# Layer 0 of a two-layer kernel: zeros stored in pieces, expert weights loaded as steps, and a new step order

### Which function is being tuned?

```python
# layer 0, attention: chunks of 64 tokens, 16 heads of 16
q, k, v = rmsnorm(x @ Wq), rmsnorm(x @ Wk), rmsnorm(x @ Wv)
g, gt = x @ Wg, log_sigmoid(x @ Wgt) / 16
bc = cumsum(gt within a chunk); decay = exp(bc_i - bc_j), lower triangle
o = (q k^T * decay) v + (q exp(bc)) S        # S: state, updated chunk by chunk
out = (silu(g) * rmsnorm(o)) @ Wo
# layer 0, experts: E = 8, hidden 128, two per token
scale[t, e] = softmax(x @ gate_w), top 2 kept
y = sum_e (silu(xs_e @ w1[e]) * (xs_e @ w3[e])) @ w2[e],   xs_e = scale[:, e] * x
```

### What does the change do?

The zero fill of a sorted buffer becomes ten steps (`zf`) of up to four tiles, and the loads of the expert weights, of Wo and of the routing token become eight steps (`wl`, with w2 in two halves), so that the order can place each by itself. All of `L0_ORDER` is given new ranks, of which a few rows are shown. What is computed is the same.

```diff
@@ L0_ORDER @@
-    "x_ld": [0, 27, 62, 112, 277, 390, 470, 630],
+    "x_ld": [0, 19, 89, 191, 235, 376, 667, 859],
+    "zf": [109, 119, 12, 29, 7, 20, 1, 10, 27, 9, 111, 114, 58, 78, 69, 50, 67, 62, 47, 63],
+    "wl": [13, 21, 71, 54, 41, 35, 2, 93],
...
-    "xt": [28, 26, 66, 69, 137, 141, 299, 279, 570, 551, 583, 506, 771, 768, 925, 924],
+    "xt": [22, 18, 90, 92, 194, 190, 237, 234, 380, 375, 774, 781, 876, 863, 933, 939],
...
-    "rst": [65, 198, 367, 579, 658, 918, 1133, 1751],
+    "rst": [100, 178, 372, 670, 801, 960, 1254, 1750],
...
-    "rld": [80, 79, 118, 101, 228, 222, 264, 255, 374, 381, 442, 460, 604, 598, 749, 715, 892, 836, 1009, 1092, 1212,
+    "rld": [168, 174, 208, 215, 247, 273, 303, 350, 461, 434, 560, 512, 694, 699, 727, 748, 919, 887, 1222, 1145,
...
-    "sc": [123, 115, 175, 217, 322, 302, 411, 445, 559, 531, 723, 677, 851, 792, 971, 1052, 1175, 1259, 1449, 1595,
+    "sc": [205, 246, 278, 302, 419, 385, 529, 474, 572, 584, 669, 720, 889, 823, 1185, 1110, 1262, 1390, 1643, 1629,
...
@@ layer0, SyncE @@
-                    for c, name in enumerate(("L0_ffn_w1", "L0_ffn_w3")):
-                        for k in range(ND):
-                            loads.append(("up_in", WX[:, :, k, c * HID:(c + 1) * HID],
-                                          w[name][:, k * P:(k + 1) * P, :].rearrange("e p n -> p e n")))
-                    loads += [
-                        ("up_in", WX[:, :, 2], w["L0_ffn_w2"].rearrange("e p n -> p e n")),
-                        ("wo_in", Wo[:], w["L0_attn_Wo"].rearrange(rows, p=P)),
-                        ("tok_in", tok[:],
...
+                def later_weights(i):
+                    if i < 2 * ND:
+                        c, k = divmod(i, ND)
+                        name = ("L0_ffn_w1", "L0_ffn_w3")[c]
+                        sem, dst = "up_in", WX[:, :, k, c * HID:(c + 1) * HID]
+                        src = w[name][:, k * P:(k + 1) * P, :].rearrange("e p n -> p e n")
+                    elif i < 2 * ND + 2:
+                        half = slice((i - 2 * ND) * E // 2, (i - 2 * ND + 1) * E // 2)
...
+                    sp.dma_start(dst, src).then_inc(over[sem], 16)
...
-                def zero_fill(half):
+                def zero_fill(g, i):
                     sp.wait_ge(s["consts"], 1)
-                    sp.dma_start(scr["sorted"][half][:].rearrange("(j p) d -> p j d", p=P), mid(zrow[:], MT)) \
-                      .then_inc(over[f"zero_in{half}"], 16)
+                    first, last = i * ZF, min((i + 1) * ZF, MT)
+                    sp.dma_start(scr["sorted"][g][first * P:last * P].rearrange("(j p) d -> p j d", p=P),
+                                 mid(zrow[:], last - first)).then_inc(over[f"zero_in{g}"], 16)
...
                         x_ld(b)
                         if b == 0:
                             weights()
-                        elif b < 3:
-                            zero_fill(b - 1)
+                    elif what == "wl":
+                        later_weights(b)
+                    elif what == "zf":
+                        zero_fill(b, i)
...
@@ layer0, GpSimd @@
-                        pool.wait_ge(over[f"zero_in{g}"], 16)
+                        pool.wait_ge(over[f"zero_in{g}"], 16 * ((MT + ZF - 1) // ZF))
```

More of the change, by code:

```diff
@@ L87 @@
 L0_ORDER = {
-    "x_ld": [0, 27, 62, 112, 277, 390, 470, 630],
[6 rows of a table removed]
-    "agg": [20, 46, 91, 212, 320, 447, 513, 684],
[4 rows of a table removed]
-    "xtv": [29, 74, 158, 287, 580, 516, 773, 926],
-    "xta": [30, 73, 146, 306, 577, 594, 782, 928],
[3 rows of a table removed]
-    "smc": [33, 119, 184, 376, 611, 788, 837, 941],
[11 rows of a table removed]
-    "src": [57, 195, 362, 572, 655, 916, 1121, 1746],
[5 rows of a table removed]
-    "rst": [65, 198, 367, 579, 658, 918, 1133, 1751],
-    "qs": [67, 102, 77, 116, 223, 244, 292, 303, 433, 483, 613, 510, 667, 719, 789, 852, 947, 949, 1090, 1135, 1622,
-        1674, 1802, 1829, 2172, 2456, 2442, 2467, 2510, 2548, 2678, 2699],
@@ L126 @@
[L126 to L129, removed]
[3 rows of a table removed]
-    "qsc": [76, 120, 171, 221, 291, 304, 432, 485, 601, 512, 652, 713, 790, 826, 962, 961, 1088, 1139, 1627, 1469,
-        1815, 1827, 2150, 2269, 2366, 2466, 2507, 2549, 2625, 2594, 2765, 2791],
@@ L135 @@
-    "qtc": [78, 113, 153, 154, 293, 254, 337, 317, 523, 527, 612, 556, 764, 762, 907, 934, 1144, 1168, 1205, 1286,
-        1673, 1716, 1976, 1984, 2440, 2464, 2455, 2483, 2710, 2707, 2746, 2735],
-    "rld": [80, 79, 118, 101, 228, 222, 264, 255, 374, 381, 442, 460, 604, 598, 749, 715, 892, 836, 1009, 1092, 1212,
[7 rows of a table removed]
-    "ktc": [98, 114, 152, 142, 215, 259, 331, 315, 550, 467, 608, 548, 841, 744, 895, 849, 1162, 1241, 1251, 1575,
[44 rows of a table removed]
-    "ogt": [340, 338, 343, 336, 425, 496, 543, 582, 797, 806, 798, 812, 1765, 1805, 1854, 1864, 2262, 2036, 2175,
-        2128, 2606, 2563, 2517, 2485, 2674, 2688, 2689, 2709, 2836, 2847, 2860, 2863],
@@ L192 @@
-    "ogc": [347, 344, 348, 342, 437, 504, 567, 596, 825, 828, 821, 850, 1773, 1817, 1862, 1869, 2268, 2041, 2182,
[12 rows of a table removed]
-    "sca": [542, 533, 505, 515, 599, 593, 615, 575, 644, 631, 654, 659, 708, 692, 746, 701, 745, 736, 779, 752, 772,
[54 rows of a table removed]
-    "yst": [1007, 1005, 996, 1037, 1084, 1079, 1087, 1109, 1174, 1179, 1163, 1206, 1269, 1263, 1252, 1287, 1332,
[4 rows of a table removed]
-    "gad": [1654, 1760, 1667, 1690, 1836, 1955, 1732, 1848, 1712, 1719, 1660, 1785, 1930, 1910, 2076, 1981, 1678,
[11 rows of a table removed]
-    "xns": [1892, 1863, 2049, 1900, 2020, 2109, 2081, 2073, 2097, 2152, 2158, 2155, 2184, 2203, 2209, 2207, 2647,
[4 rows of a table removed]
+    "x_ld": [0, 19, 89, 191, 235, 376, 667, 859],
[4 rows of a table added]
@@ new lines @@
+    "agg": [8, 55, 177, 223, 301, 476, 714, 901],
[4 rows of a table added]
+    "xtv": [23, 95, 197, 239, 384, 789, 869, 943],
+    "xta": [24, 97, 198, 242, 387, 783, 885, 940],
[6 rows of a table added]
+    "vgc": [60, 38, 64, 33, 158, 171, 192, 203, 421, 513, 524, 508, 629, 734, 715, 758, 846, 862, 866, 877, 1650,
[4 rows of a table added]
+    "smc": [44, 117, 206, 248, 634, 815, 910, 973],
[16 rows of a table added]
+    "src": [96, 176, 368, 664, 796, 954, 1092, 1748],
+    "qt": [99, 118, 269, 261, 339, 307, 423, 389, 559, 546, 577, 592, 777, 785, 983, 959, 1196, 1120, 1272, 1402,
+        1696, 1667, 2392, 2032, 2448, 2409, 2476, 2502, 2656, 2731, 2720, 2771],
@@ new lines @@
+    "rst": [100, 178, 372, 670, 801, 960, 1254, 1750],
[5 rows of a table added]
+    "qtc": [115, 130, 274, 268, 346, 312, 428, 430, 567, 553, 604, 609, 839, 811, 996, 968, 1205, 1129, 1295, 1410,
+        1707, 1700, 2400, 2038, 2455, 2414, 2487, 2508, 2664, 2741, 2744, 2777],
+    "qst": [116, 122, 212, 259, 338, 322, 492, 452, 544, 535, 640, 700, 922, 893, 1155, 1093, 1281, 1311, 1720, 1688,
+        2066, 2053, 2257, 2297, 2469, 2484, 2608, 2564, 2697, 2733, 2798, 2833],
+    "ktc": [120, 141, 216, 267, 378, 381, 440, 400, 563, 575, 624, 607, 883, 798, 935, 938, 1238, 1157, 1312, 1465,
+        1710, 1714, 2072, 2076, 2464, 2491, 2489, 2509, 2658, 2762, 2759, 2784],
@@ new lines @@
+    "qsc": [123, 128, 214, 266, 351, 326, 501, 457, 549, 547, 660, 722, 930, 903, 1161, 1105, 1292, 1322, 1727, 1692,
[15 rows of a table added]
+    "rld": [168, 174, 208, 215, 247, 273, 303, 350, 461, 434, 560, 512, 694, 699, 727, 748, 919, 887, 1222, 1145,
[35 rows of a table added]
+    "ogt": [340, 365, 431, 395, 632, 618, 764, 770, 1003, 1007, 1062, 1076, 1896, 1835, 1968, 1857, 2322, 2362, 2460,
[6 rows of a table added]
+    "sca": [373, 441, 424, 386, 455, 490, 481, 448, 509, 526, 533, 514, 596, 580, 630, 569, 681, 626, 696, 617, 725,
+        672, 754, 704, 769, 732, 803, 761, 837, 812, 855, 831, 1132, 1116, 1094, 1108, 1189, 1180, 1220, 1204, 1247,
+        1301, 1286, 1271, 1317, 1361, 1380, 1371, 1400, 1430, 1447, 1460, 1480, 1527, 1504, 1547, 1534, 1587, 1576,
+        1593, 1614, 1638, 1630, 1646],
@@ L282 @@
+    "ogc": [391, 410, 437, 425, 636, 627, 873, 776, 1012, 1015, 1068, 1085, 1903, 1839, 1987, 1869, 2327, 2369, 2467,
[55 rows of a table added]
+    "yst": [955, 967, 1025, 1020, 1027, 1043, 1107, 1101, 1104, 1111, 1187, 1175, 1184, 1202, 1265, 1268, 1257, 1293,
[4 rows of a table added]
+    "gad": [1716, 1689, 1647, 1656, 1884, 1684, 1959, 1867, 1670, 1664, 1703, 1765, 2041, 1901, 2065, 1983, 1752,
[11 rows of a table added]
+    "xns": [1874, 1849, 1877, 1890, 1992, 1969, 2128, 2162, 2098, 2104, 2178, 2197, 2334, 2390, 2430, 2235, 2654,
[4 rows of a table added]
 }
@@ L309 @@
 MTR = (MT + 1) // 2
-GROUPED = {"pf", "n", "rg", "xr", "sx", "sca", "ld", "tt", "tc", "up", "si", "hd", "ht", "hc", "dn", "yc", "yst", "gad"}
+ZF = 4
+GROUPED = {"pf", "zf", "n", "rg", "xr", "sx", "sca", "ld", "tt", "tc", "up", "si", "hd", "ht", "hc", "dn", "yc", "yst", "gad"}
 WX_ROW = 3 * D
```

(23 more changed lines are left out.)

### What does the profiler show before the change?

How to read it: one execution, slowest core, us unless ns; L and a number is a source line. 1 busy time by engine, 2 the same in 40 slices (tenths; PEclk the granted TensorE clock), 3 DMA queues, 4 the chain that set the end, 5 groups by cost and what they waited for, 6 DMA issues and landing times.

```text
span 1823.5 us, 43471 instructions
## 1 busy us (share of the span) xinstructions
PE 1631.7 (89%) x13450; PEld 992.6 (54%) x13450; DVE 1480.7 (81%) x2750; ACT 1339.8 (73%) x3221; POOL 1362.4 (75%) x1114
## 2 busy tenths in 40 slices
PE   5599698888987688889999999989999999999988
PEld 3466466666655345346456456546556545545645
DVE  3598565227557798989999999999998999998997
ACT  3376466576666486877987897897897897788775
POOL 2005848857067138899899899899899999989996
PEclk9799799999989889989999999999999999999999
DMA  9533335568556574347346347445534445444530
GB/s 292 172 95 106 93 118 163 179 153 210 164 104 126 156 197 132 107 135 173 116 125 162 99 123 167 117 123 152 150 112 139 133 135 157 128 141 135 127 93 24
DMA packets 169658, 252.30 MB, mean 138 GB/s; under 512 B 30840, under 2 KB 113976, under 8 KB 169432
## 3 DMA queue, kind: packets, MB, share of 16 engines
q1 hardware_dynamic: 157144, 232.74, 45.7%
q0 software_dynamic: 12288, 16.79, 4.5%
HBM read 170.44 MB, written 75.86 MB: 135 GB/s over the span
## 4 chain that ended last, share of the span: by engine, by line
PE 32%; DVE 11%; issue 8%; ACT 7%; POOL 5%; DMA 2%; SPq 1%; DVEq 0%; POOLq 0%; ACTq 0%
PE bank L2370 29%; DVE bank L2893 3%; POOL HB L2321 3%; PE bank L2470 2%; DVE HB L2893 2%; POOL HB L2327 2%; DVE SU L2865 2%; DVE HB L2898 1%; ACT bank L2683 1%; ACT PR L2721 1%; ACT PT L2605 1%; DMA dd_scratch<-SU 1%; ACT PR L2714 1%; DMA BC<-ssm_scratch 1%; PE bank L2498 1%
## 5 line engine op out<-in xcount | busy, mean ns | idle before, releaser
L2321 POOL TENSOR_TENSOR HB<-DD,BC 128x512 f32<-128x512 f32 x512 | 640.7, 1278 | 99.1 <-DMA DD<-SU 46.2
L2683 ACT ACTIVATE bank<-DD,A 128x512 f32<-128x512 f32 x512 | 349.5, 694 | 116.3 <-DVE HB L2898 75.4
L2327 POOL TENSOR_TENSOR HB<-HB,BC 128x512 f32<-128x512 f32 x256 | 324.0, 1280 | 31.7 <-DVE HB L2893 31.1
L2893 DVE TENSOR_TENSOR_SCAN bank<-bank,HB 128x512 f32<-128x512 f32 x256 | 310.9, 1214 | 21.8 <-ACT bank L2683 17.2
L2893 DVE TENSOR_TENSOR_SCAN HB<-bank,HB 128x512 f32<-128x512 f32 x256 | 310.2, 1212 | 8.3 <-ACT bank L2683 5.4
L2898 DVE TENSOR_TENSOR HB<-bank,BC 128x512 f32<-128x512 f32 x256 | 175.4, 685 | 15.9 <-DVE bank L2893 0.9
L731 POOL DMA_INDIRECT X<-expert_out_scratch,slot x64 | 108.1, 1689 | 90.5 <-DMA expert_out_scratch<-YS 64.2
L2370 PE MATMUL bank<-HB,fold 128*32 128x512 f32 x1024 | 137.0, 608 | 20.9 <-DVE HB L2898 10.1
L2470 PEld LDWEIGHTS bank<-ident,PR 128*128 128x128 f32 x768 | 87.1, 142 | 81.2 <-issue 44.5
L2470 PE MATMUL bank<-ident,PR 128*128 128x128 f32 x768 | 115.0, 282 | 16.6 <-ACT PR L2721 6.8
L2370 PE MATMUL bank<-XT,edge 128*128 128x512 f32 x256 | 124.3, 620 | 2.3 <-ACT XT L2605 2.0
(11 more groups left out here) (287 smaller groups left out, 3669.8 us busy)
## 6 DMA issues: line engine op xcount, KB each, us to landing
DD<-dd_scratch SPq DMA_DIRECT2D x488, 128.0 KB, 3.2
ROW<-row_scratch SPq DMA_DIRECT2D x64, 256.0 KB, 4.3
BC<-ssm_scratch SPq DMA_DIRECT2D x128, 128.0 KB, 4.0
US<-us_scratch SPq DMA_DIRECT2D x32, 512.0 KB, 4.9
dd_scratch<-SU SPq DMA_DIRECT2D x16, 1024.0 KB, 5.7
us_scratch<-SU SPq DMA_DIRECT2D x15, 1024.0 KB, 6.5
sorted_scratch<-zrow SPq DMA_DIRECT2D x2, 4992.0 KB, 19.9
XL<-sorted_scratch SPq DMA_DIRECT2D x78, 128.0 KB, 3.2
```

Of the source, the lines that this page charges most:

```text
L2321: done(pool.tensor_tensor(HB[:, c % HR], du, bc, ALU.mult), "dbu")
L2327: done(pool.tensor_tensor(h, h, bc, ALU.mult), "cg")
L2683: done(act.activation(PD[n % 2][:], delta, ACT.Exp, scale=A[:, k:k + 1]), "dA")
L2893: done(dve.tensor_tensor_scan(h if n % 2 else dA, dA, h, 0.0, ALU.mult, ALU.add), "scan")
```

### How long did it take before?

| | |
|---|---|
| median of 3 runs | 1821.66 us (1817.04 to 1824.84) |
| the profiled execution: its time, its span | 1825.28 us, 1823.5 us |
| busy in the span: TensorE, VectorE, ScalarE, GpSimd | 1631.7, 1480.7, 1339.8, 1362.4 us |
| layer 0's last barrier in the trace | about 609 us |
| zeros to a sorted buffer | 2 stores of 4992 KB, 19.9 us to landing each |
| w1 and w3 to WX, w2 to WX | 4 loads of 512 KB, 1 of 1024 KB |

### What was predicted before the run?

The prediction took layer 0 to be bound by waits in in-order queues more than by any full engine. It summed 5 + 8 = 13 us off, less 1 us for issues, to 1810 us, range 1796 to 1826.

### What happened to the run time?

Change in run time: -2.5%.

The median went from 1819.35 us to 1773.07 us (1772.64 to 1774.8): ratio 0.9745, 95% interval 0.9717 to 0.9773, so 46.3 us faster. The profiled execution after has a span of 1773.1 us. The first load of layer 1 is issued at 610.5 us before and at 557.4 us after; layer 1 itself takes 1213.0 and 1215.7 us. The whole gain lies in layer 0.

The account below looks back on a forecast made before the run.

Parts of the forecast that it names:

- what bounds layer 0: Layer 0: waits in in-order queues bind it more than any full engine; TensorE works only 57.34 of its first 100 us.
- the hole at the start: Layer 0 at 50 to 70 us: TensorE, nearly idle while waiting for Q, gets filled; 5 + 8 = 13 us off.
- 1 us for issues: SyncE queue: splitting the expert weights costs a few more issues and no wait the rows show; 1 us lost.
- 7 to 9 were counted for other steps: Between row store and first scores of batch 0: projections of batch 1 and inputs of batch 2 occupy TensorE; 7 to 9 us.
- an earlier ROW: Start of layer 0: the decay row's store overlaps the last four of twenty zero pieces, so its load comes earlier; 5 us.
- the rest of layer 0 is arranged anew with the same work, and I expect it neither better nor worse on average: Layer 0's other steps: same work in a new arrangement, expected neither better nor worse on average; no gain counted.
- The way to end slower that it feared: In 500 us after the hole, in-order engines wait for later tiles: 20 us lost, about 1830 us; chance of slower 0.12.

### Why was the prediction wrong?

**The main cause.** The new order of layer 0's steps is the whole gain: with the zeros and weights stored and loaded in bulk as before, and only the order changed, the kernel took 1773.63 us (ratio 0.9749), as the full change did (1773.07 us, ratio 0.9745). With the transfers split and the order kept it took 1823.53 us against 1822.83 (ratio 1.0008). In the traces the order works in two places. It puts inputs and routing of the first four batches ahead, so that TensorE stands less at the start and the sort of their rows starts at 104.3 us in place of 151.9; what of this is the earlier sort and what the filled start was not separated. And it does the attention steps that this postpones in the stretch of expert tiles, in TensorE's gaps. With the new order only up to the end of that sort, and the old order behind it, 25.8 us were saved (1795.82 against 1821.57); with the old order up to there and the new one behind it, 12.9 us (1811.85 against 1824.71). These two make 38.7 us of the 46.3; with intervals of 11.3 to 32.2 and 9.1 to 20.1 us, whether the rest needs both parts stays open.

**Right: what bounds layer 0.** The prediction said that layer 0 is bound by waits in in-order queues, and that only layer 0 changes. TensorE was idle for 119.3 us of layer 0's 610.5 before, and for 81.1 of 557.4 after, while layer 1 went from 1213.0 to 1215.7 us.

**Right in size: the hole at the start.** It counted 13 us from a hole at 50 to 70 us, in which TensorE worked only 1.24 us, less 1 us for issues. TensorE's busy time in the first 100 us rose from 57.34 to 71.80 us, 14.5 us more, and in the 20 us of the hole to 16.0 us. Of the 13 us, 7 to 9 were counted for other steps, projections and inputs of the next batches, put in the place of the wait; the trace of after shows such steps there, from 50.8 to 64.0 us. What the filled hole alone is worth in the kernel's time was not measured.

**Wrong in cause: 5 us of it from an earlier ROW.** It said that ROW (the decay row, stored and loaded again) comes 5 us earlier because only sixteen of twenty zero pieces stand ahead of its store. ROW's loads did start earlier, at 51.02 us in place of 60.73, and the first scan at 61.3 in place of 65.8. But the new order with bulk zeros loaded ROW at 59.6 us, had TensorE at work for 16.9 us of the 20 us, and was as fast; before, after and in this order, five scans start in the first 100 us. The hole was filled by other steps. That the 13 us came out near the 14.5 is in part luck, as 5 of them stood for something that did not bring the gain. Splitting the transfers alone measured a ratio of 1.0008, with the DMA engines at a share of 0.73 in the first 100 us before and of 0.98 from 50 to 60 us. The Trainium skill (Perfetto Trace Analysis, DMA Optimizations) says that splitting transfers may let some start sooner, and that the whole may be done sooner where the DMA engines are generally idle. They were not idle here, so the run does not contradict that condition.

**The step that failed: "the rest of layer 0 is arranged anew with the same work, and I expect it neither better nor worse on average".** That rest, put at nothing, was most of the gain: the prediction came to 1810 us, and the median was 1773.07. After the first 100 us TensorE's idle time fell by 23.8 us (76.7 of 510.5 us before, 52.9 of 457.4 after), and its busy time for the same matmuls, for which the sum had no term, fell by 14.8 us over layer 0. The prediction read the diff only around the hole. The same change moves the step that counts out places for the rows of group 0 (`pf`) from rank 449 of 2896 to rank 289 of 2924, and the trace of before shows why that deserved a look: GpSimd, which does the sort, works 14.71 of the first 151.9 us, and behind the sort the expert tiles run with TensorE waiting for their loads and for the hidden rows (total us, times, longest us, in the stretch of expert tiles before):

```profile
PE bank L927 <- DMA XL<-sorted_scratch: 10.1, 4, 3.5
PE bank L941 <- DVE HS L1465: 9.2, 9, 3.0
```

After, the load is no longer among the waits that head the list, and the other is small:

```profile
PE bank L953 <- DVE HS L1477: 1.4, 3, 0.7
```

TensorE's idle time in the expert stretches fell from 30.4 to 12.9 us, as postponed attention is placed between the tiles. The placing counts, and not the postponed work or the early sort by itself: with the new order only up to the end of the first sort and the old behind it, the same work was postponed and 27.5 us stayed idle; with the old order up to the last routing step and the new behind it, the sort started at 151.9 us as before and only 12.9 us were idle.

**The way to end slower that it feared did not come.** It named an in-order engine that waits for a tile that comes later than planned, 1830 us. An order can cost that much and more: two orders merged from the old and the new list step by step took 1967.31 and 2076.06 us, with the same work, and TensorE was idle for 212.1 and 268.7 us of their layer 0. The new list doesn't show it.

**A theory that fell.** In both traces layer 0 ends about 455 us behind the start of the first sort (458.6 and 453.1 us), which looks as if that start alone set the end. It doesn't: one of the merged orders starts the sort at 128.9 us and ends layer 0 620.8 us later, and the new order up to the end of the sort with the old rest ends it 474.7 us later.

### What carries over to other kernels?

Where all engines run in-order queues cut from one list, read a new order by when a long chain can start (here the routing that lets an otherwise idle GpSimd start the sort), and by what the postponed work then fills; a wait in view, like the one for ROW, can be filled without being shortened. A change that touches transfers and order at once should be split into the two before it is explained: here one half gave a ratio of 1.0008 and the other all of the gain. An early start keeps its full gain only if the steps that it pushes back find room later: 25.8 of 46.3 us were kept when they did not. So a plan is better made as one than merged from two, as both merges here were slower than either list.

### What did the runs show of the hardware?

TensorE's granted clock was low where it had stood and high where it was kept at work. At 50 to 70 us, where it worked 1.24 us before, the granted clock was 0.57 and 0.50 of full speed in the two halves, near or at the lower of its two levels, 1.2 of 2.4 GHz; after, with 16.0 us of work, it was 0.96 and 0.90. Over layer 0 TensorE's busy time for the same 6914 matmuls was 491.2 us at a mean granted clock of 0.92 before, and 537.6 at 0.85 and 591.4 at 0.78 in the two merged orders, in which it was idle for 212.1 and 268.7 us in place of 119.3. Scaling the 491.2 us by the clocks gives, as an estimate, 532 and 579 us, so the clock explains most of the difference: an idle gap was paid there once as idle time and a second time in the matmuls.

Between before and after the same estimate gives 481 us at 0.94, where 476.3 were measured, so perhaps 10 of the 14.8 us are the clock. The small differences do not follow the mean clock alone: with the new order up to the end of the first sort and the old rest it took 485.0 us at 0.94, and with the old order up to the last routing step and the new rest 476.3 us at 0.93.
